# Layer norm without the reciprocal root ahead of the transpose, products issued by operand halves, and new issue lists, in a three-block transformer kernel on eight cores

## The chip, the cores and the metric

The kernel runs on one Trainium2 chip, on 8 cores at once. Each core works alone on its own rows: two cores share one sequence, and the second of them computes what it needs of the first half again. The metric is the device time of the slowest core in microseconds (us). Before the change it is 283.08 us, the median of 3 runs (282.88 to 283.22).

## What is computed

The input x is 4 sequences of 1024 rows of 512 numbers, float32. With `ln(x) = (x - mean) / sqrt(var + 1e-5)`:

```python
x = x + 0.5 * ffn(ln(x));  x = x + attn(ln(x));  x = x + 0.5 * ffn(ln(x))
def ffn(x):                       # W 512x512, lora_A 8x16x512, lora_B 8x512x16, gate_w 8x512
    logits = x @ gate_w.T + gate_b              # top 2 of 8, softmax over the two
    return x @ W.T + b + sum over the chosen e of gate_e * (x @ A_e.T) @ B_e.T
def attn(x):
    q, k, v = split(rms(x) @ w_qkv.T);  q, k = rms(q), rms(k);  w = exp(k)
    y = sigmoid(q) * cumsum(w * v) / (cumsum(w) + 1e-6)      # along the sequence
    u, g = split(y @ w_swiglu.T)                              # 2 x 2048
    return x + u * silu(g) @ w_out.T
```

Every product is made of three fp32r matmuls: each operand is split into a high part and the remainder, and high by high, high by low and low by high are added ("hh", "hl", "lh").

## The kernel before

A core has 8 tiles of 128 rows. Tiles 0 to 3 are the prefix (only their sums of w and w*v are needed, for the carry of the cumulative sums); tiles 4 to 7 are the body. Five engines run, each by a list of words `name:tile` written out by hand (`PE_STAGE1`, `DVE_STAGE1`, `ACT_STAGE1`, `POOL_STAGE1`, `SP_STAGE1`); an engine works its own list strictly in order, so an entry that waits holds all behind it.

Stage 1 does the first feed-forward block and the attention's front for one tile after the other:

- `st1` (DVE, L764 and L766): mean and variance. `rstd1` (POOL, L992 to L1000): add eps, root by `pow`, and `shift = -mean * root`. `norm1` (ACT, L646): `x * root + shift`. `T1` (PE, L411): four 128x128 transposes into a PSUM bank. `T1hi` (ACT, L611) and `T1lo` (DVE, L747): the halves xt_hi and xt_lo of the transposed tile.
- `AG` (PE, L437 to L441): lora A and gate logits. `choice` and `gating` (DVE, L786 to L816) with `ex` (ACT): top 2 and gates. `TG`, `TGhi`, `TGlo`: the gated lora activations transposed and split. `WAa`, `WAb` (PE, L405 to L407): the product with W, 6 matmuls each, kt 0 and 1, then kt 2 and 3. `WB`: 3 matmuls with lora B into the same bank. `x1` (DVE, L867): x + 0.5 * bank.
- `st2`, `rstd2`, `norm2`, `T2`, `T2hi`, `T2lo`: the same for the second norm, whose root also contains the rms norm. `K`, `V`, `Q` (PE): 12 matmuls each. `ksq`, `kscale`, `kexp` (ACT L686, POOL L1037 and L1038, ACT L690): rms of k, then exp. `wv` (DVE, L881), `accw`, `accv` (POOL): sums of the prefix; `TPW`, `TPV` (PE) and `carry` (DVE, L834) turn them; `TW`, `TWV`, `TE` (PE), `scanw`, `scanv`, `den`, `recipa`, `recipb`, `ymul` (DVE): the cumulative sums and y of the body tiles.

The weights of stage 1 lie in `resident`; 10 pieces of it (`PIECE`; piece 0 for AG, 1 and 2 for W, 3 for lora B, 4 and 5 for K, 6 and 7 for V, 8 and 9 for Q) are loaded through four staging buffers, then split: high by ACT (`hi:n`, L611), low by DVE or POOL (`lo:n`, L747 and L1069). On POOL a piece of 1024 columns takes some 2.4 us. Each matmul group waits on both halves of its operands (`xt_lo`, `res_wait`).

Stage 2 multiplies y with the streamed weights in 22 passes. Early passes fill PE while the last y is being made: `early_gate`, `early_up` work on three body tiles, and `pe_stage2` waits `last_ylo` before the last one. Stage 3 is the second feed-forward block on the four body tiles, partly under the last passes of stage 2 (`PE_UNDER`, `DVE_UNDER`), the rest after it (`PE_TAIL`, `DVE_TAIL`, `POOL_TAIL`). There the norm is on DVE (L770) and waits for POOL's root (L980, L981).

Of the kernel before, what the change touches and what calls it, by code (L numbers as in the profile page):

```python
# [101 lines left out]
SP_STAGE1 = (  # L102
    "x:0 x:1 const:0 piece:0 bias:0 x:2 gbias:0 piece:1 piece:2 piece:3 piece:4 x:3 piece:5 piece:6 piece:7  "
    "x:4 x:5 piece:8 piece:9 x:6 x:7 rec:0 rec:1")
# [18 lines left out]
            21: "WAa:0 TG:1"}
DVE_UNDER = {16: "x2:0 st:0 norm:0 x2:1",
            17: "st:1 Tlo:0 norm:1",
            18: "Tlo:1 choice:0",
            19: "gating:0 choice:1",
# [27 lines left out]
def build_program(nc, x, resident, stream, bias, gate_bias, consts, out):  # L155
    with ExitStack() as ctx:
# [273 lines left out]
        def pe_lora_a(pe, k, n):  # L430

            b, (hi, lo) = ag_bank(k, n), xt(k, n)
            pe.wait_ge(S[f"xt_lo{SET[k]}"], n + 1)
            for kt in range(KT):
                w, cols = slice(O_AG + kt * AG, O_AG + (kt + 1) * AG), slice(kt * P, (kt + 1) * P)
                if kt == KT - 1:
                    pe.matmul(b[:, 0:AG], lo[:, cols], res_hi[:, w], start=False, stop=False)  # L437
                last = pe.matmul(b[:, 0:2 * AG].rearrange("p (h a) -> p h a", h=2), hi[:, cols], res[:, :, w],
                                 start=kt == 0, stop=kt == KT - 1)
                if kt < KT - 1:  # L440
                    pe.matmul(b[:, 0:AG], lo[:, cols], res_hi[:, w], start=False, stop=False)  # L441
# [6 lines left out]
        def pe_lora_b(pe, k, n):  # L448
            pe.wait_ge(S[f"gt_lo{SET[k]}"], n + 1)
            mm3(pe, w_bank(k, n)[:, :], gt_hi[k][:, :], gt_lo[k][:, :], res_hi[:, O_B:O_K], res_lo[:, O_B:O_K],  # L450
                False, True).then_inc(S[f"wb_done{SET[k]}"], 1)

        def pe_stage1(pe, name, n):
# [1 line left out]
            if name == "T1":
                pe_transpose_norm(pe, 1, n)
            elif name == "AG":
                if n > 1:
                    pe.wait_ge(S["gated1"], n if n > 2 else 1)
                if m > 2:  # L460
                    pe.wait_ge(S["cumwv_ready"], m - 2)
                if n == 0:
                    res_wait(pe, O_W)
                pe_lora_a(pe, 1, n)
            elif name == "WAa":
# [718 lines left out]
```

## Time and profile before

| what | before |
| --- | --- |
| time, median of 3 runs | 283.08 us |
| time of the profiled execution | 282.75 us |
| span of its slowest core (core 5) | 280.9 us |
| spans of the other cores | 278.9 to 280.4 us |
| busy: PE, weight loads, DVE, ACT, POOL | 96%, 83%, 64%, 38%, 29% of the span |
| DMA | 21.13 MB, 75 GB/s on the mean |

The page tells busy shares, the chain that ended last and the costliest groups. A matmul's row lasts longer than it holds the array: matmuls overlap, so the distance from one start to the next is the measure (0.23 us for 512 columns at the full clock). The idle time before a row and what ended it stand in brackets.

### The profile page before, as it was taken

Reading aid. Unit: us, or ns where it says so; the run is one execution under the profiler, and the core shown is the slowest. Engines: PE = TensorE matmul, PEld = TensorE weight load, DVE = VectorE, ACT = ScalarE, POOL = GpSimd, SP = SyncE. Lnnn points to the kernel's source line nnn. Section 1 sums busy time; section 2 is a strip of 40 time slices with the busy share of each in tenths; the row PEclk is TensorE's granted clock in tenths of the full one; section 3 lists DMA queues with packets and bytes.
Section 4 is the critical chain, followed back from the end, with each engine's and each line's share of the span. In section 5 each row is a group of like instructions: output and inputs, shape, how many; then the busy total and the mean of one; then the engine's idle time right before and its main releaser. Section 6 shows DMA issues by size and latency. Waiting matters only on the chain.

```text
span 280.9 us, 4195 instructions; the slowest of 8 cores (278.9 to 280.9 us)
## 1 busy us (share of the span) xinstructions
PE 270.9 (96%) x1452; PEld 231.8 (83%) x1452; DVE 179.9 (64%) x436; ACT 107.4 (38%) x208; POOL 80.4 (29%) x138
## 2 busy tenths in 40 slices
PE   5798999989999999999999999999999999999995
PEld 5676888778888887899888888888899999999883
DVE  2558875555599999997755344455456635775583
ACT  2545664155664245514533333233335411222020
POOL 4667688866434355410000000000000001400320
PEclk9579999999999999999999999999999999999999
DMA  6964510150004200001442133333135000000021
GB/s 166 284 202 121 187 39 3 53 208 0 3 0 128 96 2 0 0 5 38 145 156 63 53 111 112 112 112 95 46 122 186 2 0 3 0 2 0 0 77 75
DMA packets 5924, 21.13 MB, mean 75 GB/s; under 512 B 784, under 2 KB 912, under 8 KB 5904
## 3 DMA queue, kind: packets, MB, share of 16 engines
q1 hardware_dynamic: 5904, 20.87, 23.0%
q8 instruction: 12, 0.20, 0.3%
q14 instruction: 8, 0.07, 0.1%
HBM read 19.82 MB, written 1.05 MB: 74 GB/s over the span
## 4 chain that ended last, share of the span: by engine, by line
PE 81%; DVE 6%; POOL 5%; issue 3%; DMA 2%; ACT 1%; SPq 0%; POOLq 0%; DVEq 0%; ACTq 0%
PE bank_o L405 9%; PE bank_o L407 9%; PE bank_o L406 9%; PE bank_u L405 5%; PE bank_u L407 5%; PE bank_u L406 5%; PE side_b L407 4%; PE side_b L405 4%; PE side_b L406 4%; PE bank_g L405 3%; PE bank_g L406 3%; PE bank_g L407 3%; PE side_a L405 3%; PE side_a L407 3%; PE side_a L406 3%
## 5 line engine op out<-in xcount | busy, mean ns | idle before, releaser
L980 POOL TENSOR_SCALAR ve<-mv 128x1 f32<-128x1 f32 x4 | 0.8, 190 | 138.4 <-DVE mv L766 138.3
L747 DVE TENSOR_TENSOR res<-raw,res 128x512 fp32r<-128x512 f32 (+2 forms) x34 | 24.3, 741 | 3.4 <-ACT res L611 2.8
L611 ACT ACTIVATE h_hi<-hid 128x256 fp32r<-128x256 f32 (+1 forms) x22 | 11.3, 515 | 38.0 <-DVE hid L939 38.0
L611 ACT ACTIVATE res<-raw 128x512 fp32r<-128x512 f32 (+2 forms) x36 | 23.3, 682 | 2.2 <-DMA raw<-resident 2.2
L747 DVE TENSOR_TENSOR h_lo<-hid,h_hi 128x256 fp32r<-128x256 f32 (+1 forms) x22 | 12.0, 546 | 12.8 <-ACT h_hi L611 12.8
L933 DVE SCALAR_TENSOR_TENSOR hid<-hid,bank_g 128x256 f32<-128x256 f32 (+1 forms) x14 | 7.2, 514 | 18.7 <-ACT hid L725 18.6
L646 ACT ACTIVATE norm<-x,shift,rs 128x512 f32<-128x512 f32 x16 | 13.0, 811 | 14.6 <-POOL shift L1000 14.6
L405 PE MATMUL bank_o<-res,xt_hi 128*128 128x512 f32 x40 | 16.9, 423 | 1.0 <-DVE xt_lo L747 1.0
L407 PE MATMUL bank_o<-res,xt_lo 128*128 128x512 f32 x40 | 16.2, 404 | 0.0
L406 PE MATMUL bank_o<-res,xt_hi 128*128 128x512 f32 x40 | 16.1, 402 | 0.0
L933 DVE SCALAR_TENSOR_TENSOR hid<-hid,side_a 128x512 f32<-128x512 f32 (+1 forms) x8 | 4.7, 587 | 17.8 <-ACT hid L725 17.6
L405 PE MATMUL bank_o<-res,h_hi 128*128 128x512 f32 x40 | 15.8, 394 | 0.0
L407 PE MATMUL bank_o<-res,h_lo 128*128 128x512 f32 x40 | 15.7, 392 | 0.0
L406 PE MATMUL bank_o<-res,h_hi 128*128 128x512 f32 x40 | 15.6, 390 | 0.0
L725 ACT ACTIVATE hid<-bank_g 128x256 f32<-128x256 f32 (+1 forms) x14 | 6.4, 460 | 23.4 <-PE bank_g L407 23.4
L764 DVE BATCH_NORM_STATS2 bn<-x 128x6 f32<-128x512 f32 x16 | 11.0, 690 | 4.0 <-DMA x<-x_rows 3.7
L405 PE MATMUL bank_u<-res,xt_hi 128*128 128x512 f32 x32 | 13.0, 406 | 0.1
L405 PE MATMUL side_b<-res,xt_hi 128*128 128x512 f32 x32 | 12.8, 400 | 0.0
L686 ACT ACTIVATE w_tok<-bank_u 128x512 f32<-128x512 f32 x8 | 4.8, 597 | 20.8 <-PE bank_u L407 17.5
L407 PE MATMUL bank_u<-res,xt_lo 128*128 128x512 f32 x32 | 12.5, 392 | 0.0
L407 PE MATMUL side_b<-res,xt_lo 128*128 128x512 f32 x32 | 12.5, 392 | 0.0
L406 PE MATMUL bank_u<-res,xt_hi 128*128 128x512 f32 x32 | 12.5, 389 | 0.0
(292 smaller groups left out, 867.7 us busy)
## 6 DMA issues: line engine op xcount, KB each, us to landing
raw<-stream SPq DMA_DIRECT2D x16, 768.0 KB, 4.7
raw<-resident SPq DMA_DIRECT2D x5, 512.0 KB, 5.1
x<-x_rows SPq DMA_DIRECT2D x8, 256.0 KB, 3.7
skip<-resident SPq DMA_DIRECT2D x2, 512.0 KB, 7.0
out_rows<-skip SPq DMA_DIRECT2D x4, 256.0 KB, 2.0
body_tok<-resident SPq DMA_DIRECT2D x1, 512.0 KB, 6.6
raw<-resident SPq DMA_DIRECT2D x1, 272.0 KB, 5.5
half_bias<-bias SPq DMA_DIRECT2D x1, 256.0 KB, 6.0
```

The lines of the kernel that those rows point to most:

```text
L405: pe.matmul(acc, st_hi, mv_hi, start=start, stop=False)
L406: pe.matmul(acc, st_hi, mv_lo, start=False, stop=False)
L407: return pe.matmul(acc, st_lo, mv_hi, start=False, stop=stop)
L611: act.activation(dst, src, ACT.Copy).then_inc(S[ready], 1)
L646: act.activation(norm[k][:, :], rows, ACT.Identity, bias=shift_of[k][n % 2][:, :], scale=rs_of[k][n % 2][:, k - 1:k]).then_inc(S[f"norm{k} ...
L686: act.activation(w_tok[:, :], K_BANK[:, :], ACT.Square, accum_out=qk_sum["k"][:, :])\
L725: act.activation(hid[:, toks], hidden_banks(p)[0][:, toks], ACT.Tanh, scale=0.5)\
L747: dve.tensor_tensor(lo, src, f32(hi), ALU.subtract).then_inc(S[ready], 1)
L764: o(dve.bn_stats(bn6[:, :], rows))
L933: dve.scalar_tensor_tensor(out=hid[:, toks], in0=hid[:, toks], scalar=1.0, in1=gate[:, toks], op0=ALU.add, op1=ALU.mult).then_inc(S["gate_ ...
L980: o(pool.tensor_scalar(ve[:, 0:1], mv[:, 1:2], LN_EPS, 1.0, ALU.add, ALU.mult))
```

## The change

1. `norm` no longer waits for the root. Stage 1's norms become `mean - x` on ACT (scale -1, bias mean), waiting for `stats` alone; the tail's becomes `x - mean` on DVE. The root is applied where products are read: `choice` multiplies the logits by it (`scalar_tensor_tensor` in the place of `tensor_tensor`), `x1` and `x3` multiply the bank by `scale[:, 1:2]` (0.5 * root with its sign), `wv` multiplies v by it, and in `kscale` and `qscale` the added constant becomes `RMS_EPS` times a per-row number. The sign is turned for k (`k_neg`) in the place of q (`q_neg`).
2. The three kinds of matmul of a product are issued as groups of their own (`Whh`, `Whl`, `Wlh`, four matmuls each; halves `a` and `b` for tile 0), each waiting only for the operand half it reads: hh for `xt_hi` and the high weights, hl for the low weights, lh for `xt_lo`. `AG` becomes `AGh` and `AGl`, `WB` becomes `WBh` (2 matmuls) and `WBl` (1). The count of matmuls is the same.
3. The constants come in two transfers, the identity (64 KB) by itself ahead of piece 0; pieces 1 and 2 are issued before the other constants, x of tile 2, the bias and the gate bias.
4. All lists are rewritten.

```diff
 SP_STAGE1 = (
-    "x:0 x:1 const:0 piece:0 bias:0 x:2 gbias:0 piece:1 piece:2 piece:3 piece:4 x:3 piece:5 piece:6 piece:7  "
-    "x:4 x:5 piece:8 piece:9 x:6 x:7 rec:0 rec:1")
+    "x:0 x:1 ident:0 piece:0 piece:1 piece:2 const:0 gbias:0 piece:3 x:2 bias:0 x:3 piece:4 piece:5 piece:6  "
+    "piece:7 x:4 x:5 piece:8 piece:9 x:6 x:7 rec:0 rec:1")
 PE_STAGE1 = (
-    "T1:0 T1:1 AG:0 AG:1 T1:2 WAa:0 TG:0 WAa:1 WAb:0 WB:0 TG:1 WAb:1 WAa:2 WB:1 T2:0 AG:2 WAb:2 T1:3 K:0  "
...
-    "WB:4 K:3 AG:5 T1:6 WAa:5 V:3 T2:4 WAb:5 AG:6 TG:5 K:4 TPV:4 WB:5 TPW:4 T1:7 Q:4 TW:4 V:4 TG:6 T2:5  "
...
-    "T2:7 V:6 TE:6 K:7 TWV:6 Q:7 TW:7 V:7 TE:7 early_gate:0 TWV:7 early_up:0 early_up:1 early_gate:1")
+    "T1:0 T1:1 AGh:0 AGl:0 Whha:0 AGh:1 AGl:1 Whhb:0 Whh:1 Wlha:0 TG:0 Wlhb:0 Whla:0 Whlb:0 Wlh:1 WBh:0  "
+    "WBl:0 T1:2 TG:1 Whl:1 WBh:1 WBl:1 Whh:2 Whl:2 AGh:2 T1:3 AGl:2 T2:0 Wlh:2 Whh:3 Whl:3 Khha:0 Khhb:0  "
...
+    "Klh:3 T2:4 Whl:5 Qhha:4 AGh:6 TG:5 Vhh:3 AGl:6 Vhl:3 Vlh:3 Qhhb:4 Khh:4 Khl:4 Klh:4 Qlha:4 TPW:4 Wlh:5  "
+    "WBh:5 TPV:4 WBl:5 Qlhb:4 Vhh:4 T1:7 TW:4 Qhla:4 Qhlb:4 Vhl:4 Vlh:4 Whh:6 TG:6 T2:5 TWV:4 TE:4 Khh:5  "
...
+    "Vlh:6 TE:6 Khh:7 Khl:7 Klh:7 TWV:6 Qhh:7 Qhl:7 Qlh:7 Vhh:7 TW:7 Vhl:7 Vlh:7 TE:7 early_gate:0 TWV:7  "
+    "early_gate:1 early_up:0 early_up:1")
 ACT_STAGE1 = (
-    "norm1:0 hi:0 norm1:1 T1hi:0 T1hi:1 hi:1 norm1:2 ex:0 hi:2 hi:3 ex:1 TGhi:0 hi:4 TGhi:1 T1hi:2 hi:5  "
+    "norm1:0 hi:0 norm1:1 T1hi:0 hi:1 T1hi:1 hi:2 ex:0 hi:3 TGhi:0 norm1:2 ex:1 TGhi:1 T1hi:2 norm1:3  "
+    "norm2:0 hi:4 hi:5 T1hi:3 T2hi:0 norm2:1 ex:2 hi:6 hi:7 TGhi:2 T2hi:1 ksq:0 kexp:0 ex:3 norm1:4 T1hi:4  "
...
 DVE_STAGE1 = (
+    "st1:0 st1:1 lo:0 T1lo:0 lo:1 T1lo:1 choice:0 gating:0 st1:2 choice:1 TGlo:0 gating:1 st1:3 TGlo:1 x1:0  "
+    "st2:0 T1lo:2 x1:1 st2:1 choice:2 T1lo:3 T2lo:0 gating:2 lo:5 lo:7 st1:4 st1:5 T2lo:1 TGlo:2 choice:3  "
...
+    "TGlo:4 x1:4 st2:4 st1:7 T2lo:3 choice:5 gating:5 wv:2 T1lo:6 wv:3 TGlo:5 T2lo:4 choice:6 carry:4 x1:5  "
...
+    "recipb:5 scanw:6 T2lo:7 den:6 wv:6 recipa:6 recipb:6 scanv:6 ymul:6 scanw:7 den:7 wv:7 recipa:7  "
+    "recipb:7 scanv:7 ymula:7 ymulb:7 rlc:1 yloa:7 ylob:7")
 POOL_STAGE1 = (
+    "rstd1:0 rstd1:1 lo:2 lo:3 bias:0 resid1:0 rstd1:2 resid1:1 resid1:2 resid1:3 rstd1:3 lo:4 rstd2:0  "
+    "kscale:0 lo:6 rstd1:4 rstd2:1 rstd2:2 accw:0 rstd1:5 rstd1:6 kscale:1 accv:0 accw:1 resid1:4 resid1:5  "
...
@@
         def act_norm(act, k, n, rows):
-            act.wait_ge(S[f"rstd{k}"], n + 1)
+            act.wait_ge(S[f"stats{k}"], n + 1)
             if n:
                 act.wait_ge(S[f"t_done{k}"], n)
-            act.activation(norm[k][:, :], rows, ACT.Identity, bias=shift_of[k][n % 2][:, :],
-                           scale=rs_of[k][n % 2][:, k - 1:k]).then_inc(S[f"norm{k}"], 1)
+            act.activation(norm[k][:, :], rows, ACT.Identity, bias=mv_of[k][n % 2][:, 0:1],
+                           scale=-1.0).then_inc(S[f"norm{k}"], 1)
@@
-                dve.tensor_tensor(wv_tok[:, :], w_tok[:, :], V_BANK[:, :], ALU.mult).then_inc(S["wv_ready"], 1)
+                dve.wait_ge(S["rstd2"], n + 1)
+                dve.scalar_tensor_tensor(out=wv_tok[:, :], in0=V_BANK[:, :], scalar=scale_of[2][n % 4][:, 0:1],
+                                         in1=w_tok[:, :], op0=ALU.mult, op1=ALU.mult).then_inc(S["wv_ready"], 1)
@@
+        def pe_product(pe, k, n, acc, o, kind, kts=range(KT), stop=False):
+
+            tok, weight = KIND[kind]
+            part = xt(k, n)[tok]
             for kt in kts:
...
+                last = pe.matmul(acc, part[:, kt * P:(kt + 1) * P], res[:, weight, o + kt * D:o + (kt + 1) * D],
+                                 start=kind == "hh" and kt == 0, stop=stop and kt == KT - 1)
             return last
```

## Rows read from the trace of the kernel before

**Rows 1.** All cores: span and mean granted clock.

```profile
core 0: 278.9 us, clock 0.988
...
core 5: 280.9 us, clock 0.982
...
core 7: 279.7 us, clock 1.000
```

**Rows 2.** What PE waited for, core 5: total, times, longest us.

```profile
PE bank_o L411 <- ACT norm L646: 1.8, 1, 1.8
PE side_b L411 <- ACT norm L646: 1.3, 1, 1.3
PE bank_g L1128 <- POOL minus_half L1096: 1.3, 1, 1.3
PE bank_g L411 <- ACT norm L646: 1.2, 1, 1.2
PE bank_o L405 <- DVE xt_lo L747: 1.0, 1, 1.0
```

**Rows 3.** Windows, core 5: busy (x count), then granted clock, DMA share, GB/s.

```profile
5.00:10.00 5.00, 1.84 (x11) 1.23 (x9) 1.65 (x4) 2.66 (x4) 3.16 (x8) 0.79 0.86 261
10.00:15.00 5.00, 4.82 (x21) 4.30 (x20) 3.77 (x14) 3.18 (x5) 3.15 (x5) 0.50 0.91 285
15.00:20.00 5.00, 5.00 (x18) 3.95 (x17) 2.66 (x18) 2.07 (x5) 3.61 (x2) 0.69 0.60 156
...
56.00:58.00 2.00, 0.83 (x7) 0.71 (x7) 0.00 (x0) 1.62 (x4) 1.84 (x4) 1.00 0.97 329
...
98.00:112.00 14.00, 13.94 (x72) 11.43 (x71) 13.50 (x23) 7.09 (x13) 7.50 (x16) 1.00 0.00 1
...
140.00:240.00 100.00, 100.00 (x531) 85.75 (x530) 50.09 (x87) 34.12 (x67) 0.74 (x2) 1.00 0.25 84
```

**Rows 4.** Timeline of the start, core 5: start, duration, instruction, [idle before].

```profile
5.38 0.18 DVE L766 BATCH_NORM_AGGREGATE mv<-bn 128x2 f32<-128x6 f32 x1
...
6.17 0.81 ACT L646 ACTIVATE norm<-x,shift,rs 128x512 f32<-128x512 f32 x1 [4.16 <-POOL shift L1000]
...
7.66 0.66 ACT L611 ACTIVATE res<-raw 128x544 fp32r<-128x544 f32 x1 [0.68 <-DMA raw<-resident]
...
8.22 0.80 ACT L646 ACTIVATE norm<-x,shift,rs 128x512 f32<-128x512 f32 x1
...
9.53 0.69 DVE L747 TENSOR_TENSOR xt_lo<-bank_o,xt_hi 128x512 fp32r<-128x512 f32 x1 [0.46 <-ACT xt_hi L611]
...
12.32 1.06 ACT L611 ACTIVATE res<-raw 128x1024 fp32r<-128x1024 f32 x1 [1.50 <-DMA raw<-resident]
...
15.03 0.79 PE L405 MATMUL bank_o<-res,xt_hi 128*128 128x512 f32 x1
...
15.50 2.37 POOL L1069 TENSOR_TENSOR res<-skip,res 128x1024 fp32r<-128x1024 f32 x1 [1.70 <-ACT res L611]
```

**Rows 5.** Timeline, core 5: matmuls at either clock, and the second transpose.

```profile
16.48 0.63 PE L405 MATMUL bank_o<-res,xt_hi 128*128 128x512 f32 x1
16.91 0.63 PE L406 MATMUL bank_o<-res,xt_hi 128*128 128x512 f32 x1
...
24.95 0.39 PE L405 MATMUL bank_o<-res,xt_hi 128*128 128x512 f32 x1
25.18 0.39 PE L406 MATMUL bank_o<-res,xt_hi 128*128 128x512 f32 x1
...
26.34 0.60 PE L411 MATMUL bank_g<-const,norm 128*128 128x128 f32 x4
```

**Rows 6.** Timeline, core 7: the same transpose.

```profile
25.05 0.60 PE L411 MATMUL bank_g<-const,norm 128*128 128x128 f32 x4
```

**Rows 7.** Timeline, core 5, around 57 us.

```profile
56.38 0.81 ACT L646 ACTIVATE norm<-x,shift,rs 128x512 f32<-128x512 f32 x1 [2.69 <-POOL shift L1000]
...
57.24 0.66 PE L411 MATMUL bank_g<-const,norm 128*128 128x128 f32 x4 [1.17 <-ACT norm L646]
```

**Rows 8.** Timeline, core 5: the carry, and the end of stage 1.

```profile
75.48 0.69 DVE L834 TENSOR_REDUCE sum_w<-side_b 128x4 f32<-128x512 f32 x1 [2.62 <-PE side_b L411]
...
127.83 0.42 DVE L747 TENSOR_TENSOR y_lo<-w_acc,y_hi 128x256 fp32r<-128x256 f32 x1
...
129.54 0.22 PE L405 MATMUL bank_g<-y_hi,rec_hi 128*128 128x128 f32 x1
```

More of the change, by code:

```diff
@@ L119 @@
 PE_UNDER = {17: "T:0",
-            18: "AG:0 T:1",
-            19: "AG:1",
+            18: "AGh:0 AGl:0 T:1",
+            19: "AGh:1 AGl:1",
             20: "TG:0",
[L123 to L127, printed above, removed]
+            21: "TG:1 Whh:0"}
+DVE_UNDER = {16: "x2:0 x2:1 st:0 norm:0",
+            17: "st:1 norm:1 Tlo:0",
+            18: "choice:0 Tlo:1",
+            19: "choice:1 gating:0",
             20: "TGlo:0 gating:1"}
@@ L134 @@
 PE_TAIL = (
-    "WAa:1 WAb:0 WAb:1 T:2 WB:0 WB:1 T:3 AG:2 WAa:2 AG:3 WAa:3 TG:2 WAb:2 TG:3 WB:2 WAb:3 WB:3")
+    "Whl:0 Whh:1 Whl:1 Wlh:0 T:2 WBh:0 Wlh:1 WBl:0 T:3 AGh:2 AGl:2 WBh:1 WBl:1 Whh:2 Whl:2 AGh:3 AGl:3 Whh:3  "
+    "TG:2 Whl:3 Wlh:2 WBh:2 TG:3 WBl:2 Wlh:3 WBh:3 WBl:3")
 DVE_TAIL = (
-    "TGlo:1 x2:2 st:2 x2:3 norm:2 st:3 norm:3 Tlo:2 x3:0 x3:1 Tlo:3 choice:2 gating:2 choice:3 gating:3  "
-    "TGlo:2 x3:2 TGlo:3 x3:3")
+    "TGlo:1 x2:2 st:2 x2:3 norm:2 st:3 norm:3 Tlo:2 Tlo:3 choice:2 gating:2 x3:0 x3:1 choice:3 gating:3  "
+    "TGlo:2 TGlo:3 x3:2 x3:3")
 ACT_TAIL = (
@@ L428, in pe_transpose_norm, with ag_cols, pe_lora_a_hi, pe_lora_a_lo @@
             pe_transpose4(pe, t_bank(k, n), norm[k]).then_inc(S[f"t_done{SET[k]}"], 1)
-        def pe_lora_a(pe, k, n):
-            b, (hi, lo) = ag_bank(k, n), xt(k, n)
+        def ag_cols(kt):
+            return slice(O_AG + kt * AG, O_AG + (kt + 1) * AG), slice(kt * P, (kt + 1) * P)
+        def pe_lora_a_hi(pe, k, n):
+            b, hi = ag_bank(k, n), xt(k, n)[0]
+            pe.wait_ge(S[f"xt_hi{SET[k]}"], n + 1)
+            for kt in range(KT):
+                w, cols = ag_cols(kt)
+                pe.matmul(b[:, 0:2 * AG].rearrange("p (h a) -> p h a", h=2), hi[:, cols], res[:, :, w],
+                          start=kt == 0, stop=False)
+        def pe_lora_a_lo(pe, k, n):
+            b, lo = ag_bank(k, n), xt(k, n)[1]
             pe.wait_ge(S[f"xt_lo{SET[k]}"], n + 1)
             for kt in range(KT):
[L435 to L441, printed above, removed]
+                w, cols = ag_cols(kt)
+                last = pe.matmul(b[:, 0:AG], lo[:, cols], res_hi[:, w], start=False, stop=kt == KT - 1)
             last.then_inc(S[f"ag_done{SET[k]}"], 1)
@@ L446, in pe_lora_t, with pe_lora_b @@
             pe.transpose(TG_BANK[k][:, 0:P], gated[k][:, :], ident).then_inc(S[f"tg_done{SET[k]}"], 1)
[L448 to L453, printed above, removed]
-            m = n - PRE
[L455 to L465, printed above, removed]
+        def pe_lora_b(pe, k, n, part):
+            acc = w_bank(k, n)[:, :]
+            if part == 0:
+                pe.wait_ge(S[f"gt_hi{SET[k]}"], n + 1)
+                pe.matmul(acc, gt_hi[k][:, :], res_hi[:, O_B:O_K], start=False, stop=False)
+                pe.matmul(acc, gt_hi[k][:, :], res_lo[:, O_B:O_K], start=False, stop=False)
+            else:
+                pe.wait_ge(S[f"gt_lo{SET[k]}"], n + 1)
+                pe.matmul(acc, gt_lo[k][:, :], res_hi[:, O_B:O_K], start=False, stop=True)\
+                    .then_inc(S[f"wb_done{SET[k]}"], 1)
@@ L596, in pe_stage3 @@
                 pe_transpose_norm(pe, k, TILES + t)
-            elif name == "AG":
-                pe_lora_a(pe, k, TILES + t)
-            elif name == "WAa":
-                pe.wait_ge(S["x2_ready"], t + 1)
-                pe_from_x(pe, k, TILES + t, w_bank(k, TILES + t)[:, :], O_W, range(KT // 2))
-            elif name == "WAb":
-                pe_from_x(pe, k, TILES + t, w_bank(k, TILES + t)[:, :], O_W, range(KT // 2, KT), stop=False)
+            elif name == "AGh":
+                pe.wait_ge(S["xt_lo1"], TILES + t + 1)
+                pe_lora_a_hi(pe, k, TILES + t)
+            elif name == "AGl":
+                pe_lora_a_lo(pe, k, TILES + t)
+            elif name[0] == "W" and name[1:3] in KIND:
+                kind = name[1:3]
+                if kind == "hh":
+                    pe.wait_ge(S["x2_ready"], t + 1)
+                    pe.wait_ge(S["xt_hi1"], TILES + t + 1)
+                elif kind == "lh":
+                    pe.wait_ge(S["xt_lo1"], TILES + t + 1)
+                pe_product(pe, k, TILES + t, w_bank(k, TILES + t)[:, :], O_W, kind)
             elif name == "TG":
                 pe_lora_t(pe, k, TILES + t)
-            elif name == "WB":
-                pe_lora_b(pe, k, TILES + t)
+            elif name == "WBh":
+                pe_lora_b(pe, k, TILES + t, 0)
+            elif name == "WBl":
+                pe_lora_b(pe, k, TILES + t, 1)
         def act_hi(act, dst, src, ready):
@@ L785, in dve_choice @@
             dve.wait_ge(S[f"ag_done{SET[k]}"], n + 1)
-            dve.tensor_tensor(lg[k][:, :], b[:, ER:AG], gbias[:, :], ALU.add).then_inc(order, 1)
+            dve.wait_ge(S[f"rstd{SET[k]}"], n + 1)
+            scale = scale_of[k][n % 4][:, 0:1]
+            dve.scalar_tensor_tensor(out=lg[k][:, :], in0=b[:, ER:AG], scalar=scale, in1=gbias[:, :],
+                                     op0=ALU.mult, op1=ALU.add).then_inc(order, 1)
             if n and k == 1:
@@ L790, in dve_choice @@
             dve.wait_ge(order, base + 1)
-            dve.tensor_tensor(lg[k][:, :], lg[k][:, :], b[:, AG + ER:2 * AG], ALU.add).then_inc(order, 1)
+            dve.scalar_tensor_tensor(out=lg[k][:, :], in0=b[:, AG + ER:2 * AG], scalar=scale, in1=lg[k][:, :],
+                                     op0=ALU.mult, op1=ALU.add).then_inc(order, 1)
             dve.wait_ge(order, base + 3)
```

202 lines of the change are left out of this document (120 added, 82 removed), and 35 rows, old and new, of tables (ACT_STAGE1, DVE_STAGE1, PE_STAGE1, POOL_STAGE1).

## Prediction

> **What bounds the kernel now.** I read the spans of all cores first: they lie within 2 us, core 5 longest [rows 1]. The profiled execution took 282.75 us, so 1.85 us lie around the 280.9 us span; the median of the runs is 0.33 us above it. Next the waits of PE: 6.6 us in five places, four of them before 25 us and one of 1.2 us at 57 us [rows 2, 7]. The windows confirm it: PE is never idle from 140 to 240 us, and elsewhere after 25 us only around 57 us [rows 3]. Busy time alone could hide gaps, so I looked at the distance between starts: 0.43 us for 512 columns at the low clock, 0.23 us at the full one [rows 5], and after 25 us nearly every neighbour stands at 0.23 us (0.12 us for 128 and 272 columns). So the kernel is PE's row of matmuls, laid end to end from 25 to 278 us. A change can win only what PE loses: the time until it runs without a break, the low clock there, the stop at 57 us, and the tail behind its last matmul (3 us).
>
> In the start each step hangs on another. Both statistics are there at 5.6 us, but ACT starts the first norm at 6.17 us, waiting for POOL's shift, and the second at 8.22 us, behind the split of piece 0, whose transfer ends the wait at 7.66 us. Piece 1 is split from 12.32 us (after 1.50 us of waiting for the transfer), piece 2 on POOL from 15.50 us for 2.37 us, and the first product with W starts at 15.03 us [rows 4]. DMA moves 261 to 285 GB/s in that stretch [rows 3]: order of transfers is what can be changed, not speed. The granted clock is half from 7.9 to 18 us on core 5 (0.50 in the window 10 to 15 us, 0.69 in the next, the level of 1.2 GHz for part of it [rows 3]).
>
> **Part by part.** *Matmuls.* Their count and shapes stay, and so does the content of PE's row: 0 us. A group of its own brings more waits, but a wait that is met costs nothing that the starts show: 24.95 to 25.18 us is the plain 0.23 us [rows 5]. Bounds: 0, and at worst some 60 places x 0.02 us = 1 us; I take 0.
>
> *The start (A).* I walk the new lists with the durations of the rows. ACT: the first norm at about 4.8 us, then `hi:0` at 7.6, the second norm at 8.2, as before, since it stands behind `hi:0` in the new list too; so the 1.4 us won by the first norm buy nothing. `T1hi:0` to 9.6. Piece 1 (512 KB) now lies directly behind piece 0: 512 KB at 0.27 MB/us is 1.9 us, so it lands near 9.5 instead of 12.3 us, is split to 10.65, and piece 2 lands near 11.5. PE at the low clock: AG of tile 0 from 9.8 to 11.15, the first W products at 11.15 in place of 15.03. Then `AGh:1`, and `AGl:1` behind DVE's `T1lo:1` (12.5, since `lo:1` of 1.2 us is ahead of it) to 13.35; `Whhb:0`, `Whh:1`, `Wlha:0` to 15.5 with the clock coming back near 14.9, as it does on most cores; `TG:0` (gates at 14.9), then 10 matmuls: `Whlb:0` needs POOL's `lo:2` (12.3 + 2.4 = 14.7), `WBh:0` needs `lo:3` (16.0). All are met in time. `WBl:0` ends at 18.65. x of tile 2 lands near 13.5 instead of 9, which its statistics at 14.9 hide. `T1:2` to 19.1, `Whl:1`, `WBh:1`, `WBl:1` to 20.85. Before, `T2:0` starts at 25.05 us on core 7 [rows 6] and 26.34 us on core 5 [rows 5]; ahead of it stands the same content and `WAa:2` besides, 6 x 0.23 = 1.4 us. So the same content was done at 23.65 and 24.95 us. On core 7 the win is 23.65 - 20.85 = 2.8 us. On core 5, if its clock again stays low until 18 us, half of the stretch from 14.9 to 18 is lost, 1.5 us: 24.95 - 22.35 = 2.6 us. I take 2.8; bounds 1.3 (every landing 1.5 us later) and 5 (the clock doesn't fall, since PE idles less between 5 and 9 us).
>
> I went on to 48 us. `Whh:2` wants `x1:0` (20.5, met at 20.85). `Whh:3` wants `x1:1`, which wants `norm2:0` (22.3 to 23.0; PE is there at 25.5). `Khha:0` at 27.3 wants `hi:4` and `T2hi:0` (25.6), `Khla:0` at 30.2 wants `lo:4` (26.6 on POOL), `Vhla:0` at 38.7 wants `lo:6` (35.6). `Khh:1` at 34.6 wants `kexp:0` at 34, the tightest. Nothing is late.
>
> *The stop at 57 us (B).* PE waits 1.17 us for a norm, that for POOL's shift [rows 7], whose queue was full of residual adds and a piece. The norm no longer waits for POOL: 1.2 us won. What is late next is `T2hi` and the low half, 1.3 us behind the transpose, for which another tile's products cover.
>
> *POOL's longer chain.* `rstd2` and `kscale` get an instruction each more, and now stand behind more; the nearest price is 0.27 us for a small one, so `kexp` comes some 0.4 us later. It is hidden behind the V and W groups between two K products (5 us or more in the new list); uncovered it would cost 8 x 0.4 = 3 us. *DVE's fused forms* replace `tensor_tensor` by `scalar_tensor_tensor` of the same shape: 0 us, with bounds of -0.1 and 0.1 us an instruction.
>
> *The end of stage 1 (D).* DVE is busy 13.5 of 14 us from 98 to 112 us [rows 3]; from the carry at 75.48 us on it hardly rests until the last y, whose first low half ends at 127.83 + 0.42 = 128.25 us, and PE comes to use it at 129.54 us: 1.3 us of slack [rows 8]. In the new list five to six matmuls of Q stand ahead of `TPV:4`, so DVE's row starts 1.2 us later against PE's content. What is left is about nothing; I take 0.3 us lost, bounds 0 and 1.5. For K 7 the new order helps: hh and hl no longer wait for DVE's `T2lo:7`.
>
> *The tail.* Norms on DVE no longer wait for the root, but PE never waits there: 0. The last group is one matmul behind two others as before, and x3 and the store follow: 0, bounds 0.3 either way.
>
> **Sum.** 2.8 + 1.2 - 0.3 = 3.7 us. The profiled execution's 282.75 becomes 279.05, or 279.4 against the median of the runs; I give 279.2 us.
>
> **Rivals.** *DVE becomes the bound.* For: its share from 84 to 126 us, and that both bounds nearly touch at 128 us. Against: its row is released by PE's transposes, so it shifts with PE, and it idles 2.6 us ahead of the carry. If it keeps its old place by half, PE stops some 2 us ahead of stage 2: about 281.2 us.
>
> *The clock.* PE's granted clock fell once it had idled between its first products, and came back near 15 us on most cores and at 18 us on core 5. If with the new order it does not fall or comes back by 11 us, some 2 us more are won (half of 11 to 15 us): 277.1 us. If it stays low until 18 us or beyond on the slowest core, 1.5 us less: 280.7 us. The Trainium skill (TensorE: Matmul & The Clock Gate, What's actually happening) says that the throttled clock is the default and activity releases it; by that rule an earlier dense row of matmuls would bring the clock back earlier, the case of 277.1 us.
>
> *The start gains nothing*, if transfers of pieces 1 and 2 land no earlier (the first stretch of transfers, piece 0 among them, is slow: 5.5 us from issue to its split), then only B stays: 281.9 us.
>
> *Slower than before.* POOL's list holds `kscale:1` behind `rstd1:6`, that is behind statistics of an x whose transfer starts only with `x1:2`. By my walk `kexp:1` ends at 42.5 us and `Khh:2` is due near 48 us. If such a knot comes more than 6 us late, PE stands, and from the point where it has stood the 4 us that the rest wins, the kernel is slower; a knot in each of three body tiles of 2 us would give 285 us.
>
> **Chances.** Forecast (278 to 280.3 us) 0.50; more from the clock (276.5 to 278) 0.15; DVE or the low clock (280.3 to 281.5) 0.20; start gains nothing (281.5 to 282.5) 0.08; slower or no change 0.07. The range for 8 in 10 is 276.9 to 281.5 us. What this kernel's measurement can tell from no change is 0.2%, 0.57 us: faster 0.92, same 0.03, slower 0.05.
>
> **What would show it.** The first W product near 11.2 us; PE's waits without the entry near 57 us; PE at `last_ylo` within 1 us of DVE's low half near 125 us; the steady distance of 0.23 us between. Wrong if PE shows new waits for `x1`, `w_tok` or low halves between 20 and 110 us, or if its second wave of products starts after 13 us.

## The result, and the profile after

The changed kernel takes 279.38 us on the median of 4 runs (279.26 to 279.98); beside it on the same chip the kernel before took 283.15 us (282.88 to 283.88). The ratio is 0.9867, 95% interval 0.9844 to 0.9890: faster by 1.3%, against a forecast of 279.2 us. The profiled execution took 279.26 us.

All cores, span and mean granted clock (compare [rows 1]):

```profile
core 0: 275.4 us, clock 1.000
core 1: 277.4 us, clock 0.986
...
core 5: 275.2 us, clock 0.994
...
core 7: 276.2 us, clock 0.988
```

Core 1 is now the slowest, and I read it against core 5 of before. What its PE waited for (compare [rows 2]):

```profile
PE side_b L425 <- ACT norm L698: 2.0, 1, 2.0
PE bank_g L1196 <- POOL minus_one_half L1163: 1.3, 1, 1.3
PE bank_g L425 <- DVE xt_lo L799: 0.5, 1, 0.5
```

The entry of 1.2 us near 57 us is gone, and so is one of the norms at the start; 0.5 us is new. The windows, core 1 (compare [rows 3]):

```profile
5.00:10.00 5.00, 3.01 (x16) 2.25 (x16) 2.08 (x5) 3.05 (x5) 2.03 (x6) 1.00 0.96 221
10.00:15.00 5.00, 5.00 (x20) 4.48 (x19) 4.22 (x17) 2.74 (x5) 2.62 (x2) 0.53 0.94 284
15.00:20.00 5.00, 5.00 (x19) 3.90 (x18) 3.13 (x17) 1.07 (x3) 4.64 (x7) 0.79 0.97 322
48.00:52.00 4.00, 3.54 (x18) 2.55 (x17) 3.77 (x5) 0.88 (x3) 4.00 (x3) 1.00 0.13 48
56.00:58.00 2.00, 2.00 (x16) 1.78 (x15) 0.67 (x1) 0.27 (x1) 1.45 (x4) 1.00 0.00 0
98.00:112.00 14.00, 14.00 (x73) 11.63 (x72) 13.65 (x22) 6.96 (x14) 7.23 (x16) 1.00 0.00 1
140.00:240.00 100.00, 100.00 (x544) 86.00 (x543) 51.42 (x92) 33.84 (x67) 3.52 (x7) 1.00 0.25 79
```

On core 1 PE is full from 10 us on, but for 0.46 us in the window 48 to 52 us. The granted clock fell here too, from 10.3 to 17.1 us. It fell by a different stretch on each core: not at all on cores 0 and 4, for 3.4 us on cores 2, 3 and 5, for 6.8 us on cores 1, 6 and 7. Before it was 6.8 us on six cores, 10.2 us on core 5, and on core 7 it did not fall [rows 1].

The start of core 1 in the timeline (compare [rows 4] and, for the last row, [rows 5]):

```profile
5.08 0.72 ACT L698 ACTIVATE norm<-x,mv 128x512 f32<-128x512 f32 x1 [3.08 <-DVE mv L819]
...
5.95 1.06 PE L425 MATMUL bank_o<-const,norm 128*128 128x128 f32 x4
...
7.67 0.66 ACT L663 ACTIVATE res<-raw 128x544 fp32r<-128x544 f32 x1 [1.86 <-DMA raw<-resident]
8.23 0.71 ACT L698 ACTIVATE norm<-x,mv 128x512 f32<-128x512 f32 x1
...
8.99 0.66 PE L425 MATMUL side_b<-const,norm 128*128 128x128 f32 x4 [1.98 <-ACT norm L698]
...
11.08 1.16 PE L439 MATMUL bank_o<-res,xt_hi 128*128 128x512 f32 x2
...
22.23 0.40 PE L481 MATMUL side_a<-res,gt_lo 128*128 128x512 f32 x1
```

The first norm is at 5.08 us (6.17 before), but the second at 8.23 us as before, behind piece 0. The first product with W starts at 11.08 us in place of 15.03. The last row is `WBl:1`; it ends where its neighbour starts, at 22.46 us. The same content ended at 26.34 - 1.38 = 24.96 us on core 5 of before (`WAa:2`, done ahead there, taken off). So the start won 2.5 us between the slowest cores. On the median core it won 2.7 us (23.7 to 21.0 us). A low clock is not what this start lost before: core 7 kept the full clock and ended the same content at 25.05 - 1.38 = 23.67 us [rows 6], in the middle of the six cores that had 6.8 us of the low one (22.96 to 24.33 us).

The last matmul starts here, before on core 5, then after on core 1:

```profile
277.38 0.40 PE L407 MATMUL bank_o<-res,gt_lo 128*128 128x512 f32 x1
```

```profile
273.79 0.40 PE L481 MATMUL bank_o<-res,gt_lo 128*128 128x512 f32 x1
```

From the end of `WBl:1` to it, it takes 251.3 to 251.4 us on every core now. Before, it took 251.0 to 251.2 us from `T2:0`, so with the 1.4 us of `WAa:2` some 252.5 us on every core: 1.1 us won. The tail behind it grew by 0.1 us. 2.5 + 1.1 - 0.1 = 3.5 us, the difference of the spans.

Inside the 1.1 us are three things. The stop at 57 us [rows 7] is gone, 1.17 us. A stop of 0.46 us is new, at 50 us:

```profile
47.47 2.25 DVE L799 TENSOR_TENSOR res<-raw,res 128x1024 fp32r<-128x1024 f32 x1
...
49.64 0.68 DVE L799 TENSOR_TENSOR xt_lo<-bank_g,xt_hi 128x512 fp32r<-128x512 f32 x1
...
50.47 0.63 PE L425 MATMUL bank_g<-const,norm 128*128 128x128 f32 x4 [0.46 <-DVE xt_lo L799]
```

`T2:3` may write its bank only once DVE has made `T2lo:2`, and that stands behind `lo:9`, a piece's split of 2.25 us. And `AG` became shorter. Two groups of 8 matmuls, from the row of the first to that of what follows, first of before (core 5), then of after (core 1):

```profile
62.57 0.29 PE L438 MATMUL bank_o<-res,xt_hi 128*128 128x272 f32 x1
62.69 0.23 PE L441 MATMUL bank_o<-res,xt_lo 128*128 128x136 f32 x1
62.76 0.34 PE L438 MATMUL bank_o<-res,xt_hi 128*128 128x272 f32 x1
...
63.35 0.34 PE L438 MATMUL bank_o<-res,xt_hi 128*128 128x272 f32 x1
63.52 0.49 PE L411 MATMUL bank_o<-const,norm 128*128 128x128 f32 x3
```

```profile
240.64 0.66 PE L458 MATMUL side_a<-res,xt_hi 128*128 128x272 f32 x4
241.14 0.56 PE L466 MATMUL side_a<-res,xt_lo 128*128 128x136 f32 x4
241.54 0.62 PE L425 MATMUL side_b<-const,body_tok 128*128 128x128 f32 x4
```

The eight take 0.95 us before and 0.90 us now. Mixed, a wide matmul behind a narrow one is followed after 0.17 us; in a row of wide ones the distance is 0.125 us, in a row of narrow ones 0.10 us. Over the ten groups that run at the full clock after 24 us, PE holds 9.90 us before and 9.37 us now.

The end of stage 1, core 1 (compare [rows 8]):

```profile
125.56 0.75 DVE L799 TENSOR_TENSOR y_lo<-w_acc,y_hi 128x256 fp32r<-128x256 f32 x2
...
126.51 0.22 PE L419 MATMUL bank_g<-y_hi,rec_hi 128*128 128x128 f32 x1
```

Two halves in 0.75 us: the first is done near 126.0 us, and PE comes at 126.51 us. DVE's slack fell from 1.3 to 0.5 us, and PE lost nothing by it.

### The profile page after: what moved, and what is told of

It reads as the page before. It is cut to its first block, busy times and chain, and to the rows that moved or that the text cites. A ratio compares the mean times of both kernels' runs of the same rounds, so it can differ in the third digit from the quotient of the medians.

```text
span 277.4 us, 4246 instructions; the slowest of 8 cores (275.2 to 277.4 us)
## 1 busy us (share of the span) xinstructions
PE 270.4 (97%) x1452; PEld 230.9 (83%) x1452; DVE 180.8 (65%) x436; ACT 105.5 (38%) x208; POOL 82.2 (30%) x158
## 4 chain that ended last, share of the span: by engine, by line
PE 89%; POOL 5%; DMA 2%; issue 1%; ACT 1%; SPq 0%; DVE 0%; POOLq 0%
PE bank_o L439 10%; PE bank_u L439 7%; PE side_b L439 6%; PE side_a L439 6%; PE bank_o L419 5%; PE bank_o L420 5%; PE bank_o L421 5%; PE bank_g L419 3%; PE bank_g L421 3%; PE bank_g L420 3%; PE bank_u L421 3%; PE bank_u L419 3%; PE bank_u L420 3%; PE bank_o L425 2%; PE side_a L421 2%; PE side_a L419 2%
## 5 line engine op out<-in xcount | busy, mean ns | idle before, releaser
L1143 POOL TENSOR_TENSOR skip<-skip,half_bias 128x512 f32<-128x512 f32 x4 | 5.3, 1345 | 117.4 <-DVE body_tok L823 117.4
L439 PE MATMUL bank_o<-res,xt_hi 128*128 128x512 f32 x80 | 22.4, 414 | 0.0
L439 PEld LDWEIGHTS bank_o<-res,xt_hi 128*128 128x128 f32 x80 | 14.8, 196 | 2.9 <-DVE x L924 0.2
L439 PE MATMUL bank_u<-res,xt_hi 128*128 128x512 f32 x64 | 17.2, 401 | 0.0
L698 ACT ACTIVATE norm<-x,mv 128x512 f32<-128x512 f32 x16 | 11.4, 716 | 11.7 <-DVE mv L819 11.7
L439 PE MATMUL side_a<-res,xt_hi 128*128 128x512 f32 x48 | 13.9, 420 | 0.0
L439 PEld LDWEIGHTS bank_u<-res,xt_hi 128*128 128x128 f32 x64 | 11.6, 188 | 2.3
L439 PEld LDWEIGHTS side_b<-res,xt_hi 128*128 128x128 f32 x64 | 11.4, 189 | 2.1
L799 DVE TENSOR_TENSOR rec_lo<-raw,rec_hi 128x512 fp32r<-128x512 f32 x18 | 11.9, 686 | 0.3
L419 PE MATMUL bank_g<-y_hi,res 128*128 128x256 f32 (+1 forms) x36 | 11.6, 322 | 0.0
```

What stands on the lines that cost most here:

```text
L419: pe.matmul(acc, st_hi, mv_hi, start=start, stop=False)
L439: last = pe.matmul(acc, part[:, kt * P:(kt + 1) * P], res[:, weight, o + kt * D:o + (kt + 1) * D], start=kind == "hh" and kt == 0, stop=st ...
L698: act.activation(norm[k][:, :], rows, ACT.Identity, bias=mv_of[k][n % 2][:, 0:1], scale=-1.0).then_inc(S[f"norm{k}"], 1)
L799: dve.tensor_tensor(lo, src, f32(hi), ALU.subtract).then_inc(S[ready], 1)
L1143: pool.tensor_tensor(skip[t][:, :], skip[t][:, :], half_bias[:, :], ALU.add).then_inc(S["resid3"], 1)
```

## The experiments

**One part back: the old order of transfers in the changed kernel.**

```diff
-    "x:0 x:1 ident:0 piece:0 piece:1 piece:2 const:0 gbias:0 piece:3 x:2 bias:0 x:3 piece:4 piece:5 piece:6  "
+    "x:0 x:1 ident:0 const:0 piece:0 bias:0 x:2 gbias:0 piece:1 piece:2 piece:3 piece:4 x:3 piece:5 piece:6  "
```

> The changed kernel with the transfers in the order of before (constants, bias, x of tile 2 and the gate bias ahead of pieces 1 and 2; the identity still by itself). If the order of the transfers carries the win at the start, piece 1 is split from about 11.5 to 12.3 us in place of 9.3, the W products start near 13 us, WB of tile 1 ends some 2 us later, and the time is 281.0 to 281.7 us. If the groups by halves and the lists carry it, it stays at 279.2 to 279.8 us.

282.34 us (281.59 to 283.41), ratio to before 0.9964 (0.9943 to 0.9985). Undoing the transfers gives back 3.0 of the 3.8 us (2.7 us by the two ratios), more than either case expected. Spans spread from 276.5 to 281.1 us; the first W product comes between 12.0 and 14.3 us, and on the slow cores the clock is low for up to 10.2 us behind the gap.

**One part alone: the root at the reads, in the kernel before.** The code of part 1 of the change; lists, groups and transfers as before.

```diff
-            act.wait_ge(S[f"rstd{k}"], n + 1)
+            act.wait_ge(S[f"stats{k}"], n + 1)
```

> The kernel before with part 1 of the change alone (norm without the root, the root applied where products are read), its lists, groups and transfers unchanged. My working: the stop of 1.2 us at 57 us goes, the start gains nothing since the second norm stands behind the split of piece 0: 281.7 to 282.2 us. Rival: the root is nowhere else on the path and another wait takes the place of the stop: 282.9 to 283.3 us. Second rival: the shorter chain to the second norm also takes the 1.0 us wait at 24 us: 280.8 us.

285.15 us, ratio 1.0072 (1.0044 to 1.0099): 2 us slower than before, and my expectation missed. PE's waits on core 4:

```profile
PE side_b L415 <- ACT norm L650: 3.1, 1, 3.1
...
PE bank_o L409 <- DVE gt_lo L751: 0.9, 1, 0.9
PE bank_o L442 <- DVE xt_lo L751: 0.6, 2, 0.4
```

Two things take the gain. At the start `T1:0` moves from 7.0 to 5.7 us, but `T1:1` stays behind piece 0 (9.5 before, 9.8 us now). So PE stands 3.1 us in one place in the stead of 1.6 and 1.9 in two, and the low clock lies later, over real products (9.9 to 20.1 us in place of 8.1 to 14.9 us on this core). And the stop at 57 us is indeed gone, but right behind it PE waits for the low half of the gated activations, which the stop had covered:

```profile
57.74 0.60 PE L415 MATMUL bank_g<-const,norm 128*128 128x128 f32 x4
...
60.28 0.29 DVE L751 TENSOR_TENSOR gt_lo<-bank_o,gt_hi 128x128 fp32r<-128x128 f32 x1 [3.74 <-ACT gt_hi L615]
...
60.63 0.51 PE L409 MATMUL bank_o<-res,gt_hi 128*128 128x512 f32 x1 [0.90 <-DVE gt_lo L751]
```

`gt_hi` stands on ACT behind an exponential that waits for POOL's longer chain. With smaller stops of 0.2 to 0.4 us near 48, 91, 93 and 110 us, the stretch from the start's end to the last matmul is 1.0 us longer than before on every core.

**The same, with the stand filled.** Zeros are multiplied into a bank that isn't in use yet.

```diff
+                if name == "T1" and n == 1:
+                    for _ in range(12):
+                        pe.matmul(T2_BANK[:, 0:P], w_acc[:, 0:P], w_acc[:, 0:P], start=True, stop=True)
```

> The kernel before with the root alone moved to the reads (285.15 us), and twelve products of zeros on PE ahead of T1:1. There PE stands 3.1 us for the second norm, and the granted clock is low for 6.8 to 10.3 us behind it, up to 20.5 us, over real products. Theory: part of the root's loss is that one long stand and the clock behind it; filled, the last WB:1 product comes 1 to 1.5 us earlier and the stops from 48 to 110 us (about 2 us together on a core) stay: 283.6 to 284.2 us. Rival: the start is bound by transfers alone, and the clock costs nothing: 284.8 to 285.5 us.

284.52 us (ratio 1.0045, 1.0026 to 1.0064): 0.6 us less, between the two cases, while the intervals of the two ratios overlap. On six cores the clock isn't low in the start any more; `WB:1` ends at 24.9 to 25.4 us on five of them and at 26.4 us on the sixth. On core 0, the slowest, a transfer came late, the clock fell at 15.8 us, and it ends at 27.2 us. The 1.0 us behind the start stays, as it should.

**Transfers alone, in the kernel before.**

```diff
-    "x:0 x:1 const:0 piece:0 bias:0 x:2 gbias:0 piece:1 piece:2 piece:3 piece:4 x:3 piece:5 piece:6 piece:7  "
+    "x:0 x:1 const:0 piece:0 piece:1 piece:2 gbias:0 piece:3 x:2 bias:0 x:3 piece:4 piece:5 piece:6 piece:7  "
```

> The kernel before with pieces 1 and 2 ahead of gate bias, piece 3, x of tile 2 and bias, and nothing else. If transfers alone give the start, piece 1 is split near 10 us and the time falls by about 2 us to 281 us. If the old lists hold it (ACT has the norm of tile 2 ahead of the split of piece 2, and PE has the transpose of tile 2 ahead of the first W product, and x of tile 2 now lands at 13.5 us), the first W product stays at 15 us or later and the time is 282.8 to 284 us. I expect the latter.

289.41 us, ratio 1.0234 (1.0204 to 1.0264): 6 us slower, far outside both cases. PE's waits on core 1:

```profile
PE bank_o L411 <- ACT norm L646: 3.8, 2, 2.1
PE bank_u L438 <- DVE xt_lo L747: 3.4, 1, 3.4
...
PE side_b L411 <- ACT norm L646: 1.2, 1, 1.2
```

The old PE list has `T1:2` ahead of the first W product, and x of tile 2 now lands late: the first W product starts at 20 to 21 us. The pieces that came early lie unused.

**The halves joined again, in the changed kernel.**

```diff
             pe.wait_ge(S[f"xt_hi{SET[k]}"], n + 1)
+            pe.wait_ge(S[f"xt_lo{SET[k]}"], n + 1)
@@
+                    if matrix != "Q":
+                        pe.wait_ge(S[f"xt_lo{k}"], n + 1)
```

> The changed kernel, with one part undone: the hh groups of a tile (products of the high half alone) wait for the low half too, as they did before; only Q's are left as changed. Theory: the new form with two sums of its own pays because PE can go on with the high half while DVE still writes the low one. That happens where PE arrives early: at the start, and at the 0.5 us stop near 50 us, where eight matmuls of 0.11 us (0.9 us) now lie ahead of the wait. Expected: the stop near 50 us grows from 0.5 to about 1.4 us and the start loses 0.5 to 1 us, so 280.6 to 281.3 us. Rival: the lists already place the products so late that the halves never arrive singly: 279.2 to 279.7 us. What leaves PE's trace unchanged in the rows of AG (0.90 us a group of eight) belongs to the grouping and not to the wait.

288.53 us, ratio 1.0177 (1.0153 to 1.0202): 9 us more than the changed kernel, far outside both cases. PE's waits on core 4:

```profile
PE bank_u L439 <- DVE xt_lo L802: 3.0, 3, 1.3
PE bank_o L439 <- DVE xt_lo L802: 1.8, 1, 1.8
...
PE side_a L439 <- DVE xt_lo L802: 0.8, 1, 0.8
```

I had expected the loss at the start and near 50 us. It lies in five places at 21.7 (1.8 us), 29.9 (0.75), 71.5 (1.27), 86.2 (0.61) and 103.7 us (1.10), where the new list has the hh group right behind the transpose, before DVE has made the low half. The same five stops, 5.5 us in all, stand on every core. On this core and two others the clock was low for 3.4 us behind the first, which costs 1.7 more. On core 6, the slowest, the first of these stops also comes 2.3 us later than here, after 10.2 us of the low clock at the start. The stop near 50 us is gone from this core. So the split waits are what lets the new list stand at all. It does not say that the old list would gain 9 us by them: a list made for joined waits would be laid out otherwise.

**POOL's chain longer by 0.55 us in every `kscale`.**

```diff
+                if k == "k":
+                    pool.tensor_tensor(spare[:, n:n + 1], one_half[:, 0:1], minus_half[:, 0:1], ALU.pow)
```

> The changed kernel with one more POOL power of about 0.55 us in each of the eight chains that make K's scale (its result is not used). The prediction put POOL's longer chain at nothing, since POOL's work is hidden behind PE. Theory: still hidden with 0.55 us more each: 279.2 to 279.7 us. Rival: the chains release ACT's exponential and so DVE's product at the moment PE comes for them; then each of the four chains in the first stage would show, up to 4 x 0.55 = 2.2 us: 280.5 to 281.6 us.

279.79 us (ratio 0.9882). The time is hardly above the theory's, but the trace is not what it says: from the end of `WBl:1` to the last matmul it takes 252.5 us on every core in place of 251.3. Laid matmul by matmul against the changed kernel on core 3, PE loses 0.2 to 0.45 us at each of five places (34.6, 47.8, 57.5, 102.9 and 116 us) and gets the 0.48 us of the 50 us stop back. The traced execution was the longest of four (280.59 us); the other three took 279.7 to 279.8 us, and why they show less than 1.2 us is open, since they have no trace. So of 8 x 0.55 = 4.4 us 1.2 us show: the chain has a few tenths of cover.

**DVE given 2.0 us more work behind the carry.**

```diff
+                for tile in spare:
+                    dve.tensor_tensor(tile[:, :], half_bias[:, :], half_bias[:, :], ALU.add)
```

> The changed kernel with three more DVE additions of 128x512 (about 0.68 us each, 2.0 us in all) right behind the carry near 71 us, results not used. In the changed kernel DVE's last product before the second stage's first down product is ready about 0.5 us before PE comes to it; in the kernel before it was 1.3 us. Theory: DVE has only this 0.5 us left over the second half of stage 1, so 2.0 us more on it costs about 1.5 us: 280.6 to 281.2 us. Rival: DVE's idle gaps between 70 and 90 us take the load in: 279.2 to 279.7 us.

280.84 us (ratio 0.9921, 0.9906 to 0.9936): 1.5 us more than the changed kernel, as the theory has it. Its place is not the end of stage 1 but 8 us behind the carry (core 7):

```profile
80.64 0.35 DVE L874 SCALAR_TENSOR_TENSOR gated<-gated,grec,bank_o 128x128 f32<-128x128 f32 x1
...
81.13 0.30 PE L472 MATMUL bank_o<-const,gated 128*128 128x128 f32 x1 [1.67 <-DVE gated L874]
```

The three additions hold DVE for 1.8 us (74.42 to 76.23 us) and PE stops for 1.67 us, so DVE was 0.1 to 0.2 us ahead of PE here. The changed kernel shows it too, on the same core: the gated activations are ready at 77.93 + 0.35 = 78.28 us, and PE comes for them 0.2 us later.

```profile
77.93 0.35 DVE L873 SCALAR_TENSOR_TENSOR gated<-gated,grec,bank_o 128x128 f32<-128x128 f32 x1
...
78.49 0.27 PE L471 MATMUL bank_o<-const,gated 128*128 128x128 f32 x1
```

PE and DVE run nearly level from here to the end of stage 1, where DVE has 0.5 us.

**PE's gap at the start filled, in the changed kernel.** As above, with 6 products of zeros ahead of `T1:1`.

> The changed kernel with 6 matmuls on zeros between the first and the second transpose of PE, where it idles from 6.5 to 9 us. If PE's idling there is what lowers the clock, no core shows a stretch of half clock after 8 us, the slowest core comes down to the level of those that showed none (275.4 us against 277.4 us), and the time is 277.6 to 278.4 us. If the clock falls by its own schedule or from the idling before, the time stays at 279.2 to 279.9 us.

278.83 us (278.68 to 279.14; ratio 0.9856, 0.9830 to 0.9882), short of the theory and below the rival. In the profiled execution the clock stays full on seven cores (core 5 has 3.4 us of the low level), and the spans close up to 274.9 to 276.8 us. Over the four executions, 25 of the 32 cores show a mean granted clock of 0.998 or more; in the changed kernel it is 3 of 32. So zeros in the gap do keep the clock up, but not on every core, and the length of the gap alone does not decide it: core 5 fell with 0.2 us of gap left, core 7 kept the full clock with 1.5 us left. The median is 0.55 us below the changed kernel's, while the intervals of the two ratios overlap.

**Filled, and `T2lo:2` ahead of `lo:9` on DVE.**

```diff
-    "x1:2 st2:2 gating:3 T1lo:4 st1:6 wv:0 choice:4 gating:4 TGlo:3 x1:3 st2:3 lo:9 T2lo:2 T1lo:5 wv:1  "
+    "x1:2 st2:2 gating:3 T1lo:4 st1:6 wv:0 choice:4 gating:4 TGlo:3 x1:3 st2:3 T2lo:2 lo:9 T1lo:5 wv:1  "
```

> The changed kernel with two edits together: six products of zeros on PE ahead of T1:1, in the 2 us in which it waits for the second norm (alone they gave 278.83 us), and DVE's list with T2lo:2 ahead of lo:9, because PE stands 0.5 us near 50 us for T2lo:2 behind lo:9. Theory: the stop near 50 us goes and nothing takes its place: 278.1 to 278.6 us. Rival: lo:9 comes 0.7 us later and its product waits instead, or DVE, as the co-bound of stage 1, gives it back before the down products: 278.7 to 279.0 us.

278.06 us (ratio 0.9824, 0.9811 to 0.9837). No stop is left near 50 us and none took its place. The profiled execution was the quickest of six (276.70 us): its clock is full on all cores, and its spans lie within 0.5 us (274.4 to 274.9 us). In the other five, one or two cores have a mean clock of 0.992 to 0.994 and spans of 276.0 to 276.7 us.

**Zeros in the kernel before,** seven ahead of `T1:0` and seven ahead of `T1:1`.

> The kernel before, with seven products of zeros on PE ahead of T1:0 and seven ahead of T1:1, in its stands of 1.6 and 1.9 us. Theory: the stands draw the clock down for 6.8 us (10.2 us on the slowest core, from 7.9 to 18.1 us); filled, the slowest core gains what those low products cost beyond the others, 0.8 to 1.8 us: 281.3 to 282.3 us. Rival: the products of the start wait for transfers anyway, and nothing is gained: 282.8 to 283.4 us. What it gains here is the part of the change's gain that the clock alone could have brought.

284.63 us (ratio 1.0041, 1.0020 to 1.0062): slower, and neither case. The zeros are longer than the gaps; on core 6, the slowest:

```profile
6.43 3.35 PE L1133 MATMUL bank_g<-w_acc 128*128 128x128 f32 x14 [0.49 <-DMA const<-consts]
9.58 1.06 PE L411 MATMUL bank_o<-const,norm 128*128 128x128 f32 x4
10.43 1.94 PE L1133 MATMUL bank_g<-w_acc 128*128 128x128 f32 x14
...
12.21 0.60 PE L411 MATMUL side_b<-const,norm 128*128 128x128 f32 x4
```

Each product of zeros shows as two rows, so x14 is one group of seven.

`T1:1` starts 3.3 us later than on this core before, and W with it. Where the zeros pushed little it went as the theory says: on core 5 `T1:1` is 0.6 us later, the clock stays full, and `WB:1` ends at 25.0 us in place of 26.3. Where the low stretch had been 6.8 us it is otherwise: on core 4 `T1:1` is 0.7 us later, the clock stays full, and `WB:1` ends at 25.6 us in place of 25.4. On the six cores that kept the full clock throughout it ends at 25.0 to 26.2 us, against 24.3 to 26.3 us over all cores before. So the clock alone does not bring the change's 2.7 us at the start. What it would bring without the zeros in the way stays open.

**The second norm ahead of piece 0, in the changed kernel.**

```diff
-    "T1:0 T1:1 AGh:0 AGl:0 Whha:0 AGh:1 AGl:1 Whhb:0 Whh:1 Wlha:0 TG:0 Wlhb:0 Whla:0 Whlb:0 Wlh:1 WBh:0  "
+    "T1:0 T1:1 AGh:0 AGl:0 AGh:1 AGl:1 Whha:0 Whhb:0 Whh:1 Wlha:0 TG:0 Wlhb:0 Whla:0 Whlb:0 Wlh:1 WBh:0  "
-    "st1:0 st1:1 lo:0 T1lo:0 lo:1 T1lo:1 choice:0 gating:0 st1:2 choice:1 TGlo:0 gating:1 st1:3 TGlo:1 x1:0  "
+    "st1:0 st1:1 lo:0 T1lo:0 T1lo:1 lo:1 choice:0 gating:0 st1:2 choice:1 TGlo:0 gating:1 st1:3 TGlo:1 x1:0  "
-    "norm1:0 hi:0 norm1:1 T1hi:0 hi:1 T1hi:1 hi:2 ex:0 hi:3 TGhi:0 norm1:2 ex:1 TGhi:1 T1hi:2 norm1:3  "
+    "norm1:0 norm1:1 hi:0 T1hi:0 T1hi:1 hi:1 hi:2 ex:0 hi:3 TGhi:0 norm1:2 ex:1 TGhi:1 T1hi:2 norm1:3  "
```

> The changed kernel with three swaps at the start: ACT makes the second norm ahead of piece 0's split (its statistics are done near 5.7 us, it now waits behind the piece's transfer until 7.9 us), ACT and DVE split the second tile's transpose ahead of piece 1, and PE takes AG of tile 1 ahead of the first W products. Theory: PE's stops of 0.3 and 0.6 us near 10.5 and 12 us go: 278.4 to 279.0 us. Rival: the gap only moves from ahead of T1:1 to behind it, and the W products still start with piece 1: 279.2 to 279.7 us.

278.89 us (ratio 0.9845, 0.9830 to 0.9861), within the theory. `T1:1` starts at 6.8 to 7.9 us in place of 7.9 to 9.1 us. The gap moves behind it in part (1.5 us for piece 0's low half on core 7), as the rival has it, yet PE's stop near 12 us for the low half is gone, and that near 10.5 us for piece 1 shows on two of eight cores only. The median is 0.5 us lower. The intervals of the two ratios overlap.

**All three.** The swaps, the six zeros (behind `T1:1`) and DVE's order.

> As the run before, with the six products of zeros (here behind T1:1, ahead of the first AG) and DVE's T2lo:2 ahead of lo:9, which together gave 278.06 us without the swaps. Theory: the three gains add up: 277.2 to 277.8 us. Rival: the zeros and the swaps fill the same gap, so that nothing is added: 277.9 to 278.3 us.

277.10 us (276.96 to 277.12, 5 runs), ratio 0.9787 (0.9774 to 0.9800). The gains add up: 1.3 us of the run with both the filler and DVE's order and 0.5 us of the swaps would give 277.6 us. It beats the changed kernel by 2.3 us and the kernel before by 5.9 us. All cores:

```profile
core 0: 274.3 us, clock 1.000
core 1: 275.3 us, clock 1.000
core 2: 275.0 us, clock 0.992
```

## Why the prediction was right, and where it missed

- **The start, 2.8 us.** Measured 2.7 us on the median core and 2.5 us between the slowest. The forecast took its 2.8 us from core 7 of before, which stood near the median. The walk met the first W product (11.15 forecast, 11.08 us) and, with the clock back at 14.9 us, the end of `WBl:1` (20.85; the median core 21.0 us). What it didn't see is that cores differ: on core 1 the clock was low to 17.1 us and the end came at 22.46 us. That is the case that the text has for core 5, low until 18 us, 22.35 us. The cause holds: with the old transfers 3.0 us of the gain are gone. But it is the transfers together with the new lists: in the old lists the new order of transfers costs 6 us. The sentence that the first norm's earlier start buys nothing holds too, and the reason for it, `hi:0` ahead of the second norm, was worth a swap.
- **The stop at 57 us, 1.2 us.** Gone, 1.17 us. That nothing would be late behind it holds by the new lists; with the root alone in the old lists 0.9 us come back three microseconds later.
- **"Nothing is late" up to 48 us.** Held that far, and the walk ended 2 us too early: the stop of 0.46 us is at 50 us. This is the step that failed. I followed PE's waits for data, and here it waits for a bank to be read out, by an entry that stands behind a 2.25 us split on DVE. The text had named a new wait for a low half between 20 and 110 us as a sign of being wrong, and this is one. It cost 0.46 us, and with the entry moved on DVE it is gone.
- **Matmuls, 0 us.** A group's own waits cost nothing visible, but the same matmuls in another order did change PE's row: 0.53 us won in ten `AG` groups. I had bounded this only to the side of a loss. It more than paid for the stop at 50 us: two misses that cancel. Together with a start 0.3 us short of the forecast and 0.3 us at the end of stage 1 that were not lost, that the sum came out to 0.2 us is in part luck.
- **POOL's longer chain, 0 us.** The cover is thinner than the 5 us I gave it: 0.55 us more shows at five places. What the 0.4 us of the change itself cost, no run separates.
- **The end of stage 1, 0.3 us lost.** PE lost nothing there. The slack fell to 0.5 us, and near 78 us DVE has 0.2 us: the rival in which DVE becomes the bound was that near.
- **The clock.** The rival that it doesn't fall came true on cores 0 and 4 and not on the slowest. Its price of 2 us was too high: on these two cores `WBl:1` ends at 20.4 and 20.3 us, 0.5 us ahead of the walk's 20.85 us, since waits for a low half and for the gates (0.6 us each on core 0) take the rest. With the clock full on most cores by a filler the time was 278.83 us, not 277.1 us. The Trainium skill (TensorE: Matmul & The Clock Gate, What's actually happening) says that activity releases the throttled clock. The runs agree in the main: once zeros stand in the gap, the low stretch is gone on seven of eight cores of the profiled execution.
- **Slower than before.** The knot in POOL's list did not come. The runs show where this side really lay: the root alone costs 2 us and the transfers alone 6 us, and the whole without its split waits is 5.4 us slower than before.

Sum: forecast 2.8 + 1.2 - 0.3 = 3.7 us; between the slowest cores it is 2.5 + 1.17 + 0.53 - 0.46 = 3.74 us, and less 0.15 us of small distances that I don't place and 0.1 us in the tail that leaves 3.5 us.
